# Four graph layers on eight cores: the last product in column halves, and new orders of steps and loads

**Trace summary.** The page is one execution under the profiler, slowest core; times in us unless marked ns, Lnnn a source line. Parts: engine busy times, 40 slices in busy tenths (PEclk is TensorE's granted clock), DMA queues, the critical chain, the costliest instruction groups (busy, mean ns, idle before and its releaser), DMA issues.

```text
span 293.5 us, 5387 instructions; the slowest of 8 cores (288.1 to 293.5 us)
## 1 busy us (share of the span) xinstructions
PE 275.3 (94%) x2073; PEld 200.3 (68%) x2077; DVE 226.1 (77%) x630; ACT 163.7 (56%) x290; POOL 32.7 (11%) x58
## 2 busy tenths in 40 slices
PE   0699799999999999999999999999999989999995
PEld 0364554798867956879996577887778458778752
DVE  0878898799999999889869998653767873967475
ACT  2647629669673957777776633634516445163440
POOL 2110002613021111101100000110001011020000
PEclk9999979999999999999999999999999999999999
DMA  5949811722042221112000012000000000000003
GB/s 123 315 155 306 277 45 73 251 76 71 3 99 71 74 71 38 43 69 46 29 0 2 0 73 74 0 2 0 2 0 2 1 0 2 2 1 0 2 0 143
DMA packets 10271, 18.64 MB, mean 64 GB/s; under 512 B 1155, under 2 KB 1539, under 8 KB 10246
## 3 DMA queue, kind: packets, MB, share of 16 engines
q1 hardware_dynamic: 8944, 16.19, 17.8%
q10 hardware_dynamic: 1302, 2.11, 2.0%
HBM read 15.15 MB, written 3.15 MB: 62 GB/s over the span
## 4 chain that ended last, share of the span: by engine, by line
PE 76%; DVE 5%; ACT 3%; POOL 1%; issue 1%; DVEq 0%
PE bank_a L673 14%; PE bank_b L673 14%; PE bank_b L758 7%; PE bank_a L758 6%; PE bank_b L559 5%; PE bank_b L840 5%; PE bank_a L559 5%; PE bank_a L697 1%; PE bank_a L700 1%; PE bank_a L647 1%; PE bank_a L729 1%; PE bank_a L623 1%; PE bank_b L697 1%; PE bank_b L647 1%; PE bank_b L700 1%; PE bank_b L729 1%
## 5 line engine op out<-in xcount | busy, mean ns | idle before, releaser
L673 PE MATMUL bank_b<-hT_b,w_grav_h 128*128 128x256 f16 x128 | 21.9, 273 | 0.0
L673 PE MATMUL bank_a<-hT_a,w_grav_h 128*128 128x256 f16 x128 | 21.8, 273 | 0.1
L673 PE MATMUL bank_b<-hT_b,w_lang_h 128*128 128x256 f16 x128 | 21.6, 273 | 0.0
L673 PE MATMUL bank_a<-hT_a,w_lang_h 128*128 128x256 f16 x128 | 21.6, 273 | 0.0
L758 PE MATMUL bank_a<-w_vo_h,hT_a 128*128 128x512 f16 x64 | 20.3, 379 | 0.0
L758 PE MATMUL bank_b<-w_vo_h,hT_b 128*128 128x512 f16 x64 | 20.2, 379 | 0.0
L1439 POOL TENSOR_TENSOR rstd_a<-var_in_a,minus_half 128x2 f32<-128x2 f32 x8 | 7.0, 878 | 99.2 <-DVE var_in_a L1105 99.2
L973 ACT ACTIVATE zz_a<-bank_a 128x512 f16<-128x512 f32 x16 | 9.4, 591 | 15.6 <-PE bank_a L673 15.6
L973 ACT ACTIVATE zz_b<-bank_b 128x512 f16<-128x512 f32 x16 | 9.4, 589 | 12.5 <-PE bank_b L673 12.5
L1188 DVE SCALAR_TENSOR_TENSOR zz_b<-bank_b,zz_b 128x512 f16<-128x512 f32 x16 | 11.0, 686 | 6.5 <-ACT zz_b L973 6.3
L840 PE MATMUL bank_b<-E_b 128*128 128x512 f32 x32 | 15.3, 633 | 0.0
(11 more groups left out here) (333 smaller groups left out, 772.3 us busy)
## 6 DMA issues: line engine op xcount, KB each, us to landing
late_tile<-lang SPq DMA_DIRECT2D x8, 256.0 KB, 3.2
late_tile<-grav SPq DMA_DIRECT2D x8, 256.0 KB, 2.7
late_tile<-late_vo SPq DMA_DIRECT2D x8, 256.0 KB, 2.7
xin_a<-x SPq DMA_DIRECT2D x2, 512.0 KB, 4.6
xin_b<-x SPq DMA_DIRECT2D x2, 512.0 KB, 7.9
E_b<-v SPq DMA_DIRECT2D x2, 512.0 KB, 9.3
E_b<-o SPq DMA_DIRECT2D x2, 512.0 KB, 15.1
out<-xs_a ACTq DMA_DIRECT2D x4, 256.0 KB, 2.1
```

The costliest lines, as they stand in the source:

```text
L673: mm = pe.matmul(to, w[a][:, dt, et * P:(et + 1) * P], hT[s][part][:, dt, :], start=part == 0 and b == 0 and e == 0 and n == 0, stop=part ...
```

**Starting point.**

| what | value |
|---|---|
| median of three runs | 296.37 us |
| the profiled execution's own time | 295.27 us |
| its span, core 0 (the slowest) | 293.5 us |
| spans of the eight cores | 288.1 to 293.5 us |
| TensorE (PE) busy | 275.3 us, 94% |
| VectorE (DVE) busy | 226.1 us, 77% |
| ScalarE (ACT) busy | 163.7 us, 56% |
| PE's wait at the start of core 0 | 10.0 us |
| PE busy from 30 to 40 us, granted clock | 8.02 us, 0.86 |
| PE busy from 200 to 240 us, granted clock | 38.60 us, 1.00 |
| PE busy from 280 to 294 us | 9.88 us |

**Reference program.**

```python
h = relu(layernorm(x)); x = x + relu(adj @ (h @ att.T) + bm)        # layer 0, att = softmax of leaky relu(q + k)
h = relu(layernorm(x)); x = x + (K @ (h @ W_V.T)) @ W_O.T            # layer 1
h = relu(layernorm(x)); x = x + (adj * adj) @ h + bias               # layer 2
h = relu(layernorm(x)); x = x + (K @ (h @ W_V.T)) @ W_O.T            # layer 3, other matrices
# K = w * rows(max(zn @ zn.T, 0) * not_eye * adj) + (1 - w) * rows(exp(-d2 / (2 sigma^2)) * not_eye * adj)
# zn: normalised rows of h @ W_lang.T; d2: squared distances of the rows of h @ W_grav.T
# rows(A) = A / max(A.sum(axis=-1, keepdims=True), 1e-8)
```

**Change tried.** The last layer of the last sample (B3) is handled apart. Its second block of rows (`nt == 1`) is computed in two halves of 256 columns, in PSUM banks 1 and 2; each half has its own signal, add and store. All products of that block now follow the first block's last product. Besides, the lists of all engines and of the load queue are in a new order; some steps that matter are shown. The other lines of the diff adapt waits: VectorE waits for bias_in_place at the end of a bias step, and `factors` waits for a count that is taken from the GpSimd list.

```diff
     "load": """
-        a0X W0A W0Q0 W1Q0 W0Q1 W1Q1 b0X W5LX0 W5LX1 W0M1 W1M1 W5LX2 W3M0 W3M1 W4M0 W4M1 W2M0 W2M1 W5M0 W5M1 W5LX3
-        W6LX0 W6LX1 W6LX2 W6LX3 A0X W4VO0 W4VO1 W4LX0 W4LX1 W4LX2 W4LX3 W3BC B0X W5LS0 W5LS1 W5LS2 W5LS3 W6LS0 W6LS1
+        a0X W0A W0Q0 W1Q0 W0Q1 W1Q1 b0X W0M1 W1M1 W3M0 W3M1 W5LX0 W2M0 W2M1 W4M0 W4M1 W5M0 W5M1 W5LX1 W5LX2 W5LX3
+        W6LX0 A0X W6LX1 W4VO0 W4VO1 W6LX2 W6LX3 W4LX0 W4LX1 W4LX2 W4LX3 W3BC B0X W5LS0 W5LS1 W5LS2 W5LS3 W6LS0 W6LS1
     "pe": """
-        W0MR W0TA W3PF0 W3PF2 W3PS0 W3PS2 a0QA a0AH0 a0AH1 W3PF1 W3PS1 a0QK W3PR0 W3PR1 W3PR2 W3PR3 a0AT0 a0AT1 a0AT2
-        a0AT3 W1MR W4PR0 W2MR a0OT W4PR1 W4PR2 W4PR3 b0AH0 b0QA a1T b0AH1 a1G0 b0QK a1G1 a1L0 a1L1 b0AT0 b0AT1 b0AT2
+        W0TA W0MR W3PF1 W3PF0 W3PF2 W3PS0 W3PS1 a0QA a0AH0 a0AH1 W3PR0 a0QK W3PR1 W3PS2 W3PR2 W3PR3 a0AT0
+        W1MR a0AT1 a0AT2 a0AT3 W4PR0 a0OT W2MR W4PR1 W4PR2 W4PR3 a1T b0QA b0AH0 b0AH1 a1G0 b0QK a1G1 a1L0 a1L1 a1GG
...
     "dve": """
-        W0BR0 a0BS0 a0BS1 a0ST W0MF W0SC W0AD a0H0 a0H1 b0BS0 b0BS1 b0ST a0QM W5MX0 W0BR1 a0AH0 a0AH1 a0Q b0H0 W5MX1
-        W5MX2 b0H1 W2MX1 W2MX0 a0E0 a0E1 a0E2 a0E3 W1MX0 W1MX1 W1MF a0E4 W3MX0 W3MX1 a0RS W2MF W1SC a0OM0 a0OM1 W6MX0
+        a0BS0 a0BS1 a0ST W0MF W0SC a0H0 W0BR0 W0AD a0H1 a0QM b0BS0 b0BS1 b0ST a0AH0 a0AH1 W0BR1 a0Q W2MX1 W5MX0 W2MX0
+        a0E0 a0E1 W1MX1 W1MX0 W1MF a0E2 a0E3 a0E4 W1SC W3MX0 a0RS a0OM0 a0OM1 W3MX1 W5MX1 W2MF W1LO1 W2SC a0X0 W1FA
...
+        def ends_last(s, j, layer):
+            return (s, j, layer) == (1, PAIRS - 1, 3)
+        def y_columns(s, j, layer, nt):
+            if ends_last(s, j, layer) and nt == CT - 1:
+                return [slice(0, N // 2), slice(N // 2, N)]
+            return [slice(0, N)]
+        def y_bank(s, nt, columns):
+            return bank[s][nt + int(columns.start > 0)]
...
-                    pe.wait_ge(vl_done[s], vl_done.at(j, 2 * li + 1))
-                    product(1, 0, 0, start=True)
-                    product(1, 1, 0)
+                    if not ends:
+                        pe.wait_ge(vl_done[s], vl_done.at(j, 2 * li + 1))
+                        product(1, 0, 0, start=True)
+                        product(1, 1, 0)
                 else:
                     pe.wait_ge(vl_done[s], vl_done.at(j, 2 * li + 2))
-                    for nt in range(CT):
-                        product(nt, 0, 1, stop=True).then_inc(y_ps[s], 1)
+                    product(0, 0, 1, stop=True).then_inc(y_ps[s], 1)
+                    for columns in y_columns(s, j, layer, 1):
+                        if ends:
+                            product(1, 0, 0, start=True, columns=columns)
+                            product(1, 1, 0, columns=columns)
+                        product(1, 0, 1, stop=True, columns=columns).then_inc(y_ps[s], 1)
...
-                    act.wait_ge(x4_done[s], x4_done.at(j, ct + 1))
-                    act.dma_start(out_dram[2 * j + s][:, ct, :], xs[s][:, ct, :]).then_inc(x_stored[s], 16)
+                    for n, columns in enumerate(y_columns(s, j, 3, ct)):
+                        act.wait_ge(x4_done[s], x4_done.at(j, ct + n + 1))
+                        act.dma_start(out_dram[2 * j + s][:, ct, columns], xs[s][:, ct, columns]).then_inc(x_stored[s], 16)
...
-                dve.wait_ge(y_ps[s], y_ps.at(j, (0 if layer == 1 else 4) + nt + 1))
-                dve.scalar_tensor_tensor(xs[s][:, nt, :], bank[s][nt][:], v_unscale[:, li:li + 1], xs[s][:, nt, :],
-                                         ALU.mult, ALU.add).then_inc(done[s], 1)
+                for n, columns in enumerate(y_columns(s, j, layer, nt)):
+                    dve.wait_ge(y_ps[s], y_ps.at(j, (0 if layer == 1 else 4) + nt + n + 1))
+                    dve.scalar_tensor_tensor(xs[s][:, nt, columns], y_bank(s, nt, columns)[:, columns], v_unscale[:, li:li + 1],
+                                             xs[s][:, nt, columns], ALU.mult, ALU.add).then_inc(done[s], 1)
```

More of the change, by code:

```diff
@@ L49 @@
     "pe": """
-        W0MR W0TA W3PF0 W3PF2 W3PS0 W3PS2 a0QA a0AH0 a0AH1 W3PF1 W3PS1 a0QK W3PR0 W3PR1 W3PR2 W3PR3 a0AT0 a0AT1 a0AT2
-        a0AT3 W1MR W4PR0 W2MR a0OT W4PR1 W4PR2 W4PR3 b0AH0 b0QA a1T b0AH1 a1G0 b0QK a1G1 a1L0 a1L1 b0AT0 b0AT1 b0AT2
-        b0AT3 a1GG b0OT a1GL a1V0 a1TG a1V1 a1RL a1TL a1V2 a1V3 b1T a1KT b1G0 a1Y0 a1Y1 b1G1 b1L0 b1L1 b1GG b1GL a2S
-        b1RL b1TG b1TL b1V0 b1V1 b1V2 b1V3 b1KT A0AH0 A0QA b1Y0 b1Y1 A0AH1 B0QA a3T B0AH0 B0AH1 A0QK b2S a3G0 a3G1
-        a3L0 a3L1 B0QK a3GG b3T a3GL b3G0 b3G1 b3L0 b3L1 b3GG a3TG a3RL b3GL a3TL a3V0 a3V1 a3V2 a3V3 b3TL a3KT b3RL
@@ L55 @@
[L55 to L59, removed]
@@ L60 @@
-    "act": """
[L61 to L73, removed]
@@ L74 @@
-    "dve": """
-        W0BR0 a0BS0 a0BS1 a0ST W0MF W0SC W0AD a0H0 a0H1 b0BS0 b0BS1 b0ST a0QM W5MX0 W0BR1 a0AH0 a0AH1 a0Q b0H0 W5MX1
-        W5MX2 b0H1 W2MX1 W2MX0 a0E0 a0E1 a0E2 a0E3 W1MX0 W1MX1 W1MF a0E4 W3MX0 W3MX1 a0RS W2MF W1SC a0OM0 a0OM1 W6MX0
[L77 to L90, removed]
@@ new lines @@
+        W0TA W0MR W3PF1 W3PF0 W3PF2 W3PS0 W3PS1 a0QA a0AH0 a0AH1 W3PR0 a0QK W3PR1 W3PS2 W3PR2 W3PR3 a0AT0
+        W1MR a0AT1 a0AT2 a0AT3 W4PR0 a0OT W2MR W4PR1 W4PR2 W4PR3 a1T b0QA b0AH0 b0AH1 a1G0 b0QK a1G1 a1L0 a1L1 a1GG
+        b0AT0 b0AT1 b0AT2 b0AT3 a1GL b0OT a1TL a1V0 a1RL a1TG a1V1 a1V2 a1V3 b1T b1G0 a1KT b1G1 a1Y0 a1Y1 b1L0 b1L1
+        b1GG A0QA b1GL a2S A0AH0 b1RL b1TL b1TG b1V0 b1V1 b1V2 b1V3 b1KT A0AH1 a3T b1Y0 A0QK B0QA b1Y1 B0AH0 B0AH1
+        a3G0 a3G1 B0QK b2S a3L0 a3L1 a3GG b3T a3GL b3G0 b3G1 b3L0 b3L1 b3GG a3RL a3TG b3GL a3TL a3V0 a3V1 b3TG a3V2
@@ new lines @@
+        a3V3 b3RL a3KT b3V0 b3TL b3V1 a3Y0 a3Y1 b3V2 b3V3 A0AT0 b3KT A0AT1 A0AT2 A0AT3 b3Y0 b3Y1 A0OT B0AT0 B0AT1
+        B0AT2 B0AT3 A1T B0OT A1G0 A1G1 A1L0 A1L1 A1GG A1GL A1V0 B1T A1TL A1RL A1TG A1V1 A1V2 A1V3 A1KT B1G0 A1Y0 A1Y1
+        B1G1 B1L0 B1L1 A2S B1GL B1GG B1V0 B1V1 B1RL B1TG B1TL A3T B1V2 B1V3 B1KT A3G0 B1Y0 B1Y1 A3G1 A3L0 A3L1 B2S
+        A3GL A3GG A3V0 A3V1 A3TL B3T A3RL A3TG B3G0 B3G1 B3L0 B3L1 A3KT B3GG B3GL A3V2 B3V0 B3TG B3TL B3RL B3V1 A3V3
+        B3V2 B3V3 B3KT A3Y0 A3Y1 B3Y0 B3Y1""",
@@ new lines @@
+    "act": """
+        W0C a0N0 a0H0 W0BH0 a0N1 W0AD a0H1 a0QK a0AH0 W0BH1 a0AH1 W3CO0 a0UV a0EV0 a0EV1 a0EH0 W3CO1 b0N0 W3CO2 a0EH1
+        a0EV2 a0EV3 W3CO3 W0EX a0EH2 a0EH3 W1HI1 W2HI1 a0OM0 a0OM1 W1HI0 W2HI0 a0AT0 a0AT1 b0H0 W4CO0 W3HI1 b0H1 b0N1
+        a1N0 W4CO1 W4CO2 a1N1 W4CO3 a1T0 b0QK a1T1 b0AH0 b0AH1 W3HI0 a1G0 b0UV a1G1 b0EV0 b0EV1 b0EH0 b0EV2 b0EV3
+        b0EH1 b0EH2 b0EH3 W0SH a1L0 a1L1 b0OM0 b0OM1 a1CG a1CL b0AT0 b0AT1 a1EG b1N0 b1N1 a1V0 b1T0 b1T1 a1V1 a1KL
+        a1KT A0N0 A0N1 b1G0 b1G1 B0N0 A0H0 A0H1 W5HI0 B0N1 B0H0 W5HI1 a2N0 b1L0 b1L1 a2H0 a2H1 A0QK a2N1 W5HI2 W5HI3
+        b1CL b1CG B0H1 b1EG W6HI1 A0AH0 b1KL W6HI0 a3N0 a3N1 b1V0 b1KT b1V1 A0AH1 a3T0 W6HI2 a3T1 W6HI3 B0QK A0UV
+        W4HI0 B0AH0 B0AH1 A0EV0 b2H0 b2N0 b2H1 b2N1 a3G0 a3G1 A0EH0 W4HI1 B0UV b3N0 a3L0 a3L1 b3N1 b3T0 B0EV0 b3T1
+        W4HI2 A0EV1 W4HI3 A0EH1 b3G0 b3G1 a3CG a3CL b3L0 A0EV2 A0EV3 b3L1 B0EV1 b3CL A0EH2 b3CG a3EG a3KL a3V0 a3V1
+        B0EH0 a3KT b3EG b3KL a3ST B0EV2 B0EV3 B0EH1 b3V0 b3V1 A0EH3 B0EH2 B0EH3 b3KT A0OM0 A0OM1 A0AT0 A0AT1 A1N0 A1N1
+        B0OM0 B0OM1 A1T0 A1T1 b3ST B0AT0 B0AT1 A1G0 A1G1 A1L0 A1L1 B1N0 B1N1 A1CG A1CL A1EG A1KL B1T0 B1T1 A1KT A1V0
+        A1V1 A2H0 B1G0 B1G1 A2H1 A2N0 B1L0 A2N1 B1L1 B1CL B1CG A3N0 A3N1 B1EG B1KL A3T0 A3T1 B1KT B1V0 B1V1 A3G0 B2H0
+        B2N0 B2N1 B2H1 A3G1 A3L0 A3L1 A3CL A3CG B3N0 B3N1 B3T0 B3T1 A3KL A3EG B3G0 B3G1 B3L0 A3V0 B3L1 B3CL B3CG A3KT
+        B3EG B3V0 A3V1 B3KL B3KT B3V1 A3ST B3ST""",
@@ new lines @@
+    "dve": """
+        a0BS0 a0BS1 a0ST W0MF W0SC a0H0 W0BR0 W0AD a0H1 a0QM b0BS0 b0BS1 b0ST a0AH0 a0AH1 W0BR1 a0Q W2MX1 W5MX0 W2MX0
+        a0E0 a0E1 W1MX1 W1MX0 W1MF a0E2 a0E3 a0E4 W1SC W3MX0 a0RS a0OM0 a0OM1 W3MX1 W5MX1 W2MF W1LO1 W2SC a0X0 W1FA
+        a0X1 a1BS0 a1BS1 a1ST b0H0 b0H1 W5MX3 W1LO0 W3LO1 W5MX2 W2LO0 W2LO1 a1T0 b0QM a1T1 W6MX0 b0AH0 b0AH1 W3LO0 b0Q
+        W6MX1 W6MX2 A0BS0 A0BS1 a1G0 a1G1 b0E0 W6MX3 W4MX0 b0E1 b0E2 b0E3 W4MX1 a1DG b0E4 A0ST a1L0 a1L1 b0RS b0OM0
+        b0OM1 W4MX3 W4MX2 W3MF a1DL b0X0 b0X1 b1BS0 b1BS1 b1ST a1RW a1RL a1BG a1V0 b1T0 b1T1 B0BS0 a1K a1V1 B0BS1 a1KT
+        B0ST W3SC b1G0 b1G1 a1Y0 a1Y1 a2BS0 a2BS1 a2ST W5LO0 A0H0 A0H1 W5LO1 b1L0 b1L1 a2H0 b1DG a2H1 W5LO2 A0QM b1DL
+        W5LO3 a2S0 a2S1 a3BS0 b1RW a3BS1 b1RL a3ST b1BG b1K W6LO0 A0AH0 W6LO1 b1KT b1V0 b1V1 A0AH1 B0H0 B0H1 A0Q W6LO2
+        B0QM W6LO3 b1Y0 b2BS0 b1Y1 a3T0 a3T1 b2BS1 b2ST B0AH0 A0E0 B0AH1 b2H0 b2H1 a3G0 B0Q b2S0 b2S1 b3BS0 b3BS1 b3ST
+        W4LO0 a3G1 a3L0 a3L1 W4LO1 b3T0 b3T1 W3FA a3DG A0E1 a3DL W4LO3 b3G0 b3G1 b3L0 W4LO2 b3L1 a3RW b3DG A0E2 a3RL
+        b3DL a3BG a3K A0E3 B0E0 a3V0 a3V1 a3KT b3RW b3RL b3BG a3Y0 a3Y1 B0E1 b3K B0E2 B0E3 B0E4 A0E4 b3KT b3V0 b3V1
+        A0RS A0OM0 A0OM1 b3Y0 b3Y1 A0X0 A0X1 A1BS0 A1BS1 A1ST B0RS B0OM0 B0OM1 A1T0 A1T1 B0X0 B0X1 B1BS0 A1G0 B1BS1
```

(20 more changed lines are left out.)

**After the run.** Run time went up by 1.1%.

With the change the kernel takes 299.13 us (median of five runs, 298.49 to 300.5), against 296.37 us before (five runs, 295.74 to 296.81). The ratio is 1.0109, with a 95% interval of 1.0078 to 1.014: slower by 1.1%, where 292.2 us were forecast, with a range of 290.2 to 295.0. The profiled execution took 298.49 us; its slowest core is core 5, with a span of 296.8 us, and the eight cores span 293.7 to 296.8 us. Before, the eight cores spanned 288.1 to 293.5 us, so the mean of their spans rose by 4.4 us and the longest by 3.3. Lines of the kernel have moved: L623 is now L636, L840 is L859, L559 is L572, L1152 is L1172, L1282 is L1303.

A forecast was written before the change was run, and what follows sets the result against it. TensorE was taken to bound the kernel almost everywhere, busy 275.3 of 293.5 us. The terms summed as 296.4 - 2.0 - 1.7 - 0.4 + 0.6 - 0.7 = 292.2 us, range 290.2 to 295.0.

The forecast's parts named there:

- The wait for E4 and the clock after it: Last attention step of sample a0: removing TensorE's wait saves 2.0 us, and the lower clock going with it 1.7 us.
- The stall given back at E2 to E4: Attention of a0 on VectorE: these steps now stand behind lang1's maxima, so about 0.6 us of stall comes back.
- The opening: Start of the kernel: the transposes of adj move into TensorE's opening wait, saving 0.4 us.
- The end: Last product in halves: first add starts early, only a half add and half store follow the product; 0.7 us less.
- The other reorderings act where TensorE hardly waits: nothing: Remaining order changes: they act where TensorE hardly waits, so they were counted as no gain or loss.
- The way named to a slower kernel: Opening: lang1 lands only at 33.8 us, the steps behind its maxima end at 39.6, time 299.0 us; slower 0.06.

The follow-up runs named there:

- E1: Not a run: a VectorE step of sample b, first of the four that one follow-up run put in one piece.

**Why the prediction was wrong.**

**The main cause.** The new VectorE order puts the statistics of the next input, sample B of slot b, ahead of the step that mixes the two matrices of sample a (a1K) in layer 1. That input is issued behind a broadcast of 192 KB and landed 10.9 us after its issue, at 90.5 us; the mixture's own input was ready at 86.2 us. TensorE idled 4.2 us for it on the slowest core, 1.7 to 4.1 us on the others. On the slowest core it then worked at a granted clock of 0.50 until past 96 us, which cost two more. Two things came together: the new place in VectorE's order and the late landing. In the kernel before, the input was issued behind the same broadcast, landed after 5.2 us (4.6 to 8.9 on the eight cores), and VectorE did not wait for it on any core. With only that load moved ahead of the broadcast, all else being the changed kernel, it landed after 4.0 us (3.3 to 6.4 on the eight cores), the wait was gone on every core, and the ratio to the kernel before fell from 1.0109 to 1.0004. With only the statistics moved behind the mixture it fell to 1.0045. In the kernel before, with the statistics moved ahead of the mixture and the input landing in 3.8 to 6.2 us, TensorE waited 1.4 to 2.2 us and the ratio was 1.0066: the place costs by itself.

The Trainium skill says in "Perfetto Trace Analysis", section "Tensor Engine Instruction (MATMUL, LD_WEIGHTS)", that VectorE's execution is strictly first in, first out. The trace agrees: a step whose input was ready at 86.2 us began at 91.06 us, behind one that waited for a transfer.

**The wait for E4 and the clock after it: right on the slowest core.** Before the change TensorE waited for E4, the last part of the attention weights of sample a0, which stood on VectorE behind the maxima of the matrix lang1. The prediction had 2.0 us for the wait and 1.7 us for the low clock that followed it. The changed kernel has neither: the eight fp32 products behind that step took 3.60 us, and TensorE was busy without a pause from 30 to 50 us. Its 1.7 us hold as a whole, though not in their parts: in the timeline before, the last step takes 0.97 us where others of its kind take 0.60 (0.44 is from one start to the next), and the transposes between it and the eight products were left out. But the gap differed from core to core: of the eight cores before, only the two slowest waited as long (2.0 and 2.1 us), one waited 0.4 us and one not at all.

**The stall given back at E2 to E4, 0.6 us: too much.** The new order puts these steps behind lang1's maxima, and the prediction had lang1 landing at 29 us. The first half of lang1's maxima began at 25.95 us and E4 was done by 31.8 us, not at 34.6. No wait came back there.

**The opening, 0.4 us: right in direction, too small.** The prediction moved the four transposes of adj into TensorE's first wait, for 0.4 us; they take 1.06 us in the trace before. TensorE's first wait fell from 8.3 to 10.1 us on the eight cores to 6.5 to 9.3 us, in the middle by 1.7 us. Its first work is now the transposes, which need only adj, not a maximum of it. That wait differs between executions (6.6 to 9.2 us in the kernel that differs from the changed one only in the place of B's load), so not all of this is the change's.

**The end, 0.7 us for computing the last product's second block in two halves: right.** From the first matmul of the last product to the end of the span it is 5.6 us instead of 6.4, and the first add begins 1.5 us into it instead of 2.4.

**"The other reorderings act where TensorE hardly waits: nothing": the step that failed.** It was read from TensorE's waits in the old order. They show where TensorE stands still, not how much room the other engines have when TensorE comes earlier, nor what a new order will put in front of them. VectorE was busy 27.8 of the 30 us from 50 to 80 us and 19.1 of the 20 us from 80 to 100 us before the change: TensorE had no waits there, and VectorE no slack either. Coming to the projection of sample a at 51.9 us instead of 58.5, TensorE ran into VectorE: it idled 3.5 us from 50 to 80 us (0 before), for E of sample b and for the low parts of the projection. VectorE in its turn stood still 3.0 us of that stretch for late grav quarters, and after it 4.7 us for B's input; on none of the eight cores did it wait for a late grav quarter before the change. With the maxima of the late matrices taken over 8 of 512 columns, which relieves VectorE of 5.3 us of its work (its busy time fell from 227.2 to 221.9 us), in the kernel with B's input first, TensorE's idle time from 50 to 80 us fell from over 3 us to 0.5 us or less on every core and the ratio from 1.0004 to 0.9935; the same relief moved the kernel before by 0.2%, within its interval. That the stretch hangs on VectorE is shown by this; which part of it is work and which the wait for the late grav quarter is not, for that wait fell too, from 2.4 to 3.6 us to 0.4 to 1.9. The quarter is loaded behind A's input and two stores of 512 KB in the new load list and ahead of them in the old one; no run puts only this back.

Moves within that order didn't help. With B's input first and VectorE's steps E1 to E4 of b in one piece the waits for E of b vanished, waits of 2.0 and 1.5 us came for the norms of a and the attention of b, and the kernel took 300.3 us. With the new orders up to 50 us alone, joined to the rest of the old ones, TensorE stood 5.3 us at a's layer 1 and the kernel took 301.4 us. With B's input as in the change, and one maximum and A's statistics moved behind a's projection, it stayed at the ratio of the change, 1.0108. Which order of VectorE would keep the opening's gain was not found.

**The way named to a slower kernel (299.0 us) hit the number and not the path: that was luck.** It had lang1 landing late, at 33.8 us. lang1 came in time; an in-order wait of VectorE for a transfer did strike, but over 50 us later, at a load that wasn't looked at.

About the load, the Trainium skill says in "DMA: Bandwidth & Descriptors", section "Queues, rings and completion order", that each DMA engine takes the descriptors of one ring in order. The changed kernel fits: behind the broadcast the input took 10.9 us, ahead of it 4.0 us, and the 1.5 KB store behind it then took 7.2 us. But the order alone does not make it slow, for in the kernel before the input took 5.2 us behind the same broadcast. Why the broadcast took 9.9 us after and 4.7 before, and the input with it, is left open.

**What to carry to other kernels.**

When an order is changed on an engine that works in order, look at each step that waits for a transfer and ask what now stands behind it; a step that waited for nothing because its data had landed becomes a stall when the engines come earlier or the transfer later. A bottleneck engine's waits price only the order that they were taken from: before a gain in the opening is counted in full, see how busy the second engine is in the stretch that follows. Where a load feeds the next sample and a small broadcast stands ahead of it in the same queue, try the load first: here that one swap was worth 1.0%. And read the wait that a change is to remove on every core: here the slowest core's gap of 2.0 us was 0.4 us or nothing on two others.

**What the hardware showed beside this.**

- The eight cores of the changed kernel issued B's input between 79.1 and 83.7 us of their spans, after the broadcast. On those that issued it at 79.1 to 79.8 us it took 10.4 to 11.2 us, on those at 82.8 to 83.7 us 7.3 to 7.6 us, so that it landed within 0.9 us on all of them, at 90.2 to 91.1 us. With the cores spread wider in the kernel before, at 74.7 to 80.1 us, it took 4.6 to 8.9 us and landed at 81.2 to 86.4 us. That the cores hold each other up fits this, but wasn't tested.
- The issue itself took longer: 1.35 to 2.30 us on the queue for B's input on the eight cores of the changed kernel, 0.38 us in the kernel before, behind the same broadcast, and 0.38 us with the load ahead of it.
- From 80 to 90 us the DMA engines of core 5 were busy 0.87 of the time at 74 GB/s; before, the same core's were busy 0.26 at 66 GB/s. A high busy share meant slow transfers here, not many bytes.
